# A three-layer decoder block on eight cores: fewer groups for the second half's factor products, the bias by transfers, new orders

## The chip, the cores and the metric

One Trainium2 chip, all 8 cores, each with half of one of four sequences. Nothing is exchanged between cores. The metric is the device time of the slowest core in microseconds; lower is better.

## The reference

With `LN` a layer norm without weights, per sequence of 1,024 tokens of width 1,024:

```python
# layer 1: gated scan;  a, b: [1024, 64]
a = tanh(LN(x) @ Wa.T + ba);  b = tanh(LN(x) @ Wb.T + bb)
h[t] = a[t] * h[t-1] + b[t]
x = x + LN(x) + h @ Wout.T + bout
# layer 2: attention weights from a context alone;  ctx: [1024, 512]
q = ctx @ Wq.T + bq;  k = ctx @ Wk.T + bk
x = x + LN(x) @ softmax(q @ k.T, axis=-1).T
# layer 3: eight factors, applied to the same input and summed
x = x + (LN(x) @ factors[0..7]).sum(over factors) / sqrt(8) + bias
```

## The kernel before

**Tiles and data.** A core owns 4 token tiles of 128 (`OWN`), kept as f32 in `rows[:, t, :]`, and also reads the first 4 tiles of its sequence (`front`) for the scan. Large products run in f16 as high and low parts, three products for each pair (`products`, line 724: high by high, high by low, low by high). The sum over the eight factors is taken ahead of the product: `f_sum` holds it in 8 pieces (half `h` of the columns, piece `a` of the rows; 128 x 1,024 elements each), and each piece grows by 7 additions of 512 KB that come from HBM.

**How the factors are summed.** Pieces (0,3) and (1,0) are summed by accumulating transfers that GpSimd issues (`add_factors`, line 336), two chains side by side, each issue waiting for the last transfer of its own chain. The other six pieces are loaded into staging buffers by SyncE (line 273) and added by VectorE (`add_staged`, line 608), 42 additions in a fixed order, piece by piece. There are 11 staging buffers: 7 are parts of tensors that are no longer used by then, 4 are their own (`stage`). `STAGE_OF[n]` names the buffer of addition `n`; SyncE waits until the addition that used the buffer before is done.

**Scaling.** Pieces are turned into f16 high and low parts with a common power of two for each group of pieces (`GROUPS`). For a group: ScalarE takes the largest magnitude of each piece (`factors_max`, line 486), VectorE reduces and spreads it (`largest_spread`, lines 621 and 623), TensorE transposes that (`spread_largest`, line 817), VectorE works out the scale in six small steps (`scale`, lines 629 to 639), ScalarE makes the high part (`high_factors`, line 498), VectorE the low part (`low_factors`, line 658). The first half of the columns is one group of four pieces. The second half is four groups of one piece.

**Products of layer 3.** `ffn(t, g, first, last)` runs the products of tile `t` with group `g` into a PSUM bank `F<t><g>`; one piece is 6 products of 512 columns. `result(t, g)` (line 669) on VectorE adds the bank, scaled, to `rows`. The last tile's last group is made in two halves of 256 columns (`last_product`, `last_result`, line 680), so that its first half can be stored sooner. Outputs are stored once the last group of a half is in (line 283).

**Norms.** For the norms of layers 2 and 3, a tile passes through `mean` (GpSimd), `square` (ScalarE, line 392), `deviation` (GpSimd, lines 311 to 322), `normalise_x1` or `normalise_x2` (ScalarE, line 364), the turn on TensorE (`turn_xn2`, `turn_xn3`, line 718), then the high part (ScalarE, lines 464 and 468) and the low part (VectorE, lines 575 and 588). `attend(t, h, ..)` multiplies with the probabilities, which are made by `energies`, `energy_max`, `exponentials`, `inverse`, `divide`, `turn_probs`, `high_probs` and `low_probs` (line 552), eight row blocks of them. `attended(t, h)` (line 583) adds the result to `rows`.

**The bias.** It is loaded into all 128 partitions of `fbias_all` behind the last staged load. GpSimd adds it to each tile of `rows` (`add_bias`, line 342) once that tile's third norm has been read (`xn3_ready`), and `result` waits for it (`bias_added`).

**Order.** There are no loops over tiles that set the order: each engine's block ends in a long list of calls, written out, and each engine works through its own list in order, waiting on semaphores. `BANKS` lists for each of the 8 PSUM banks who uses it in turn; a user waits until the one before it in the list has been read. SyncE's queue is: inputs, factors, bias, stores.

## Time and profile before

| | us |
|---|---|
| median of 3 runs | 193.93 |
| the three runs | 191.86, 193.93, 204.55 |
| the profiled execution | 191.91 |
| its span (slowest core, core 3) | 190.4 |
| spans of the eight cores | 185.1 to 190.4 |
| granted clock of the cores, mean | 0.952 to 0.984 |

The profile is of one execution. The span reaches from the first to the last instruction of a core, and the 1.5 us between it and the execution's time lie around it. Busy times of TensorE are modelled from its pipelined products.

### The profile page before, as it was taken

How to read it: one execution, taken by the hardware profiler on the slowest of the kernel's cores; microseconds unless marked ns; L12 is line 12 of the kernel's file. 1: busy time of each engine (PE TensorE's matmuls, PEld its weight loads, DVE VectorE, ACT ScalarE, POOL GpSimd, SP SyncE). 2: the span in 40 equal slices, each digit the busy share in tenths (PEclk: the TensorE clock that was granted, in tenths of full speed). 3: DMA queues.
4: the chain of work that ended last, by engine and by line, in shares of the span. 5: the costliest groups of instructions: out<-in, count | busy, mean ns of one | idle time of the engine just before them, and what ended most of it. 6: DMA issues, size and time to landing. Idle time of an engine off the chain costs nothing.

```text
span 190.4 us, 2751 instructions; the slowest of 8 cores (185.1 to 190.4 us)
## 1 busy us (share of the span) xinstructions
PE 164.2 (86%) x718; PEld 84.1 (44%) x718; DVE 141.7 (74%) x217; ACT 102.4 (54%) x122; POOL 52.4 (28%) x77
## 2 busy tenths in 40 slices
PE   6999769777999877778598999999989699799992
PEld 6543454354444532344473445354534254333441
DVE  1006757664999979998099958899999759997843
ACT  0005897799997979594982087955216422002200
POOL 1001415601111122848201134005003999000000
PEclk9998889999998889999999999999999999999987
DMA  4989999999999999999999999999870000510015
GB/s 88 268 274 346 301 366 329 317 276 279 318 275 308 287 306 278 318 300 291 303 272 324 302 309 315 362 337 305 241 223 12 0 0 0 166 58 2 0 56 164
DMA packets 13966, 44.15 MB, mean 232 GB/s; under 512 B 1680, under 2 KB 2448, under 8 KB 13952
## 3 DMA queue, kind: packets, MB, share of 16 engines
q1 hardware_dynamic: 11936, 36.64, 57.9%
q0 software_dynamic: 2016, 7.34, 19.6%
q8 instruction: 6, 0.10, 0.2%
q14 instruction: 8, 0.07, 0.1%
HBM read 41.88 MB, written 2.10 MB: 231 GB/s over the span
## 4 chain that ended last, share of the span: by engine, by line
PE 29%; DMA 27%; issue 12%; DVE 10%; POOL 7%; ACT 7%; SPq 5%; DVEq 0%; POOLq 0%; ACTq 0%
PE ps L724 26%; DMA f_sum<-f_in 20%; DMA rows<-x_in 7%; POOL rstd L314 3%; DVE stats L526 3%; PE ps L718 3%; DVE f_sum L608 2%; ACT front L364 2%; SPq L249 2%; SPq L253 2%; POOL shift L322 2%; ACT f_first L498 1%; POOL spread L311 1%; POOL f_sum L336 1%; SPq L248 1%
## 5 line engine op out<-in xcount | busy, mean ns | idle before, releaser
L724 PE MATMUL ps<-pt_hi,turned_b 128*128 128x512 f16 x128 | 40.3, 379 | 2.1 <-DVE turned_b L575 1.2
L608 DVE TENSOR_TENSOR f_sum<-f_sum,stage 128x1024 f32<-128x1024 f32 x20 | 26.6, 1328 | 0.4
L724 PE MATMUL ps<-f_sum,turned_a 128*128 128x512 f16 (+1 forms) x102 | 22.9, 379 | 1.9 <-DVE rows L669 1.6
L724 PE MATMUL ps<-pt_lo,turned_b 128*128 128x512 f16 x64 | 24.3, 379 | 0.0
L336 POOL DMA_DIRECT2D f_sum<-f_in x14 | 12.4, 908 | 42.3 <-DMA f_sum<-f_in 39.5
L724 PE MATMUL ps<-f_first,turned_a 128*128 128x512 f16 x96 | 21.6, 379 | 0.7 <-DVE f_first L658 0.7
L724 PEld LDWEIGHTS ps<-pt_hi,turned_b 128*128 128x128 f16 x128 | 12.6, 98 | 16.5 <-issue 2.8
L314 POOL TENSOR_TENSOR rstd<-spread,minus_half 128x1 f32<-128x1 f32 x16 | 11.8, 738 | 25.4 <-DVE spread L533 24.2
L718 PE MATMUL ps<-ident,front 128*128 128x128 f32 x96 | 13.1, 285 | 4.7 <-ACT front L364 4.7
L757 PE MATMUL ps<-kT,qT 128*128 128x512 f32 x32 | 15.8, 628 | 1.6 <-DVE rows L570 1.6
L776 PE MATMUL ps<-turned_a,wabT 128*128 128x512 f32 x32 | 15.5, 608 | 1.7 <-ACT turned_a L432 1.7
L669 DVE SCALAR_TENSOR_TENSOR rows<-ps,w_s,rows 128x512 f32<-128x512 f32 x19 | 13.8, 747 | 3.6 <-PE ps L724 3.1
L724 PEld LDWEIGHTS ps<-f_sum,turned_a 128*128 128x128 f16 x102 | 9.7, 100 | 14.9 <-issue 7.4
L392 ACT ACTIVATE front<-rows,minus_mean 128x1024 f32<-128x1024 f32 x8 | 9.2, 1145 | 12.0 <-POOL minus_mean L303 10.9
L734 PE MATMUL ps<-turned_b,wqkT 128*128 128x512 f32 x32 | 15.6, 645 | 0.0
L364 ACT ACTIVATE front<-rows,shift,rstd 128x1024 f32<-128x1024 f32 x8 | 9.9, 1238 | 10.1 <-POOL shift L322 10.1
L718 PEld LDWEIGHTS ps<-ident,front 128*128 128x128 f32 x96 | 11.3, 146 | 9.1 <-issue 8.7
L526 DVE BATCH_NORM_STATS2 stats<-front 128x6 f32<-128x512 f32 x8 | 5.1, 685 | 13.6 <-DMA front<-x_in 13.6
L724 PEld LDWEIGHTS ps<-f_first,turned_a 128*128 128x128 f16 x96 | 9.3, 98 | 11.7 <-issue 1.2
L498 ACT ACTIVATE f_sum<-f_sum,w_s 128x1024 f16<-128x1024 f32 x4 | 4.6, 1148 | 18.4 <-DVE w_s L639 12.0
L486 ACT ACTIVATE woutT<-f_sum 128x1024 f32<-128x1024 f32 x8 | 8.4, 1053 | 10.8 <-DVE f_sum L608 10.6
L718 PE MATMUL ps<-ident,probs 128*128 128x128 f32 x64 | 8.8, 287 | 3.8 <-ACT probs L419 3.1
(88 smaller groups left out, 268.9 us busy)
## 6 DMA issues: line engine op xcount, KB each, us to landing
stage<-f_in SPq DMA_DIRECT2D x20, 512.0 KB, 12.5
f_sum<-f_in POOLq DMA_DIRECT2D x14, 512.0 KB, 9.2
front<-f_in SPq DMA_DIRECT2D x9, 512.0 KB, 12.0
f_sum<-f_in SPq DMA_DIRECT2D x8, 512.0 KB, 17.0
turned_b<-ctx_in SPq DMA_DIRECT2D x8, 256.0 KB, 6.2
front<-x_in SPq DMA_DIRECT2D x4, 512.0 KB, 9.8
rows<-x_in SPq DMA_DIRECT2D x4, 512.0 KB, 14.5
probs<-f_in SPq DMA_DIRECT2D x4, 512.0 KB, 9.4
```

Of the source, the lines that this page charges most:

```text
L314: gp.tensor_tensor(rstd[:, n:n + 1], spread[:, n:n + 1], minus_half[:, :], ALU.pow).then_inc(ln_rstd, 1)
L336: gp.dma_start(f_piece(h, a), f_in[h, a, r], accum_op=ALU.add).then_inc(f_added[h, a], 16)
L364: return nc.scalar.activation(dst, src, ACT.Identity, bias=shift[:, n:n + 1], scale=rstd[:, n:n + 1])
L392: nc.scalar.activation(front[:, t % 2, :], rows[:, t, :], ACT.Square, bias=minus_mean[:, n:n + 1], accum_out=squares[:, n:n + 1]).then_inc ...
L526: V.bn_stats(stats[:, n, 6 * h:6 * h + 6], src[:, h * HALF:(h + 1) * HALF]).then_inc(ln_parts, 1)
L608: V.tensor_tensor(f_piece(h, a), f_piece(h, a), staged(n), ALU.add)\
L669: V.scalar_tensor_tensor(rows[:, t, at], bank(f"F{t}{g}"), w_s[:, FACTORS + g, 3:4], rows[:, t, at], ALU.mult, ALU.add).then_inc(out_ready, 1)
L718: last = nc.tensor.transpose(pair(event)[:, k * P:(k + 1) * P], src[:, k * P:(k + 1) * P], ident[:, :])
L724: done = mm(ps, stationary(a), moving(b), start=first and n == 0, stop=last and n == 2)
L734: last = mm(pair(f"Q{h}")[:, i * HALF:(i + 1) * HALF], wqkT[:, k, i, :], ctxT[:, h, k, :], start=k == 0, stop=k == KC - 1)
L757: last = mm(pair(f"E{m}")[:, h * HALF:(h + 1) * HALF], qT[:, m * P:(m + 1) * P], kT[:, h * HALF:(h + 1) * HALF], start=True, stop=True)
L776: done = mm(bank(f"G{g}"), wabT[:, k, :], xn1T[:, k, :], start=k == 0, stop=k == KD - 1)
```

## The change

- `GROUPS`: the second half's pieces form two groups of two pieces (0 and 1; 2 and 3) in place of four of one. So there are three scales for layer 3 and not five, 12 banks of results to read (the last in two halves) and not 20, and the last tile's last group has four row blocks and not two.
- The bias is no longer loaded and added on GpSimd. `add_bias(t)` issues, from GpSimd's queue, a transfer that reads the bias once for each partition and accumulates into `rows[:, t, :]`. Each tile has its own semaphore. `add_bias(0)` to `(3)` are spread between the `mean`s and `deviation`s of the third norm; before, they stood behind the last one.
- The room of `fbias_all` becomes a fifth own staging buffer, the twelfth in all; `STAGE_OF` is new.
- The lists of GpSimd, ScalarE, VectorE and TensorE and the list of banks are new.

Lines without a change are left out here:

```diff
...
-OWN_STAGES, STAGES = 4, 11
+OWN_STAGES, STAGES = 5, 12
...
-GROUPS = [(0, 0, 4), (1, 0, 1), (1, 1, 2), (1, 2, 3), (1, 3, 4)]
+GROUPS = [(0, 0, 4), (1, 0, 2), (1, 2, 4)]
...
-BANKS = ("Q0 X0 X1 E0 X5 E1 E3 E5 M1 M2 E6 P5 P7 Z0 Z1 Z2 Z3".split(),
-         "Q0 X0 X1 E0 X5 E1 E3 E5 M1 M2 E6 P5 P7 Z0 Z1 Z2 Z3".split(),
-         "Q1 X4 X7 P0 E4 M0 P4 Y1 P6 F01 F31 F22 S5 F23".split(),
-         "Q1 X4 X7 P0 E4 M0 P4 Y1 P6 F30 F21 F12 F32 F13 F33".split(),
-         "X2 X6 P2 M3 E7 Y2 Y3 S3 F20".split(),
-         "X2 X6 G1 P2 M3 E7 Y2 Y3 S2 F00 F35".split(),
-         "X3 S0 E2 P1 P3 Y0 A10 A11 S1 A21 A31 S4 F14 F34".split(),
-         "X3 G0 E2 P1 P3 Y0 A00 A01 A20 A30 F10 F11 F02 F03 F04 F24".split())
+BANKS = ("Q0 X0 X1 E1 X5 P0 E3 E4 M1 P4 P5 P6 Y2 Y3 Z0 Z1 Z2 Z3".split(),
+         "Q0 X0 X1 E1 X5 P0 E3 E4 M1 P4 P5 P6 Y2 Y3 Z0 Z1 Z2 Z3".split(),
+         "Q1 E0 X6 P1 P3 M0 M3 Y0 A10 A11 A21 A31 F20 F01 S3".split(),
+         "Q1 E0 X6 P1 P3 M0 M3 Y0 A00 A01 A20 S1 A30 F10 F30 F11".split(),
+         "X2 X4 E2 P2 E5 M2 E7 P7".split(),
+         "X2 X4 E2 P2 E5 M2 E7 P7".split(),
+         "X3 S0 X7 E6 Y1 S2 F31 F12 F32".split(),
+         "X3 G0 X7 G1 E6 Y1 F00 F21 F02 F22 F33".split())
...
-STAGE_OF = [7, 8, 9, 10, 5, 6, 7, 8, 9, 10, 5, 6, 4, 7, 8, 9, 10, 0, 1, 5, 6, 4, 7, 2, 3, 8, 9, 10, 0, 1, 5, 6, 4, 7,
-            2, 3, 8, 9, 10, 0, 1, 5]
+STAGE_OF = [7, 8, 9, 10, 11, 5, 6, 7, 8, 9, 10, 11, 5, 4, 6, 7, 0, 1, 8, 9, 10, 11, 5, 4, 2, 3, 6, 7, 0, 1, 8, 9, 10,
+            11, 5, 4, 2, 3, 6, 7, 0, 1]
...
-        fbias_all = sb("fbias_all", [P, D])
...
-        wab_loaded, wout_loaded, fbias_loaded = sem("wab_loaded"), sem("wout_loaded"), sem("fbias_loaded")
+        wab_loaded, wout_loaded = sem("wab_loaded"), sem("wout_loaded")
...
-        attend_done, attend_read, x2_ready, bias_added = (
-            sem("attend_done"), sem("attend_read"), sem("x2_ready"), sem("bias_added"))
+        attend_done, attend_read, x2_ready = sem("attend_done"), sem("attend_read"), sem("x2_ready")
+        bias_added = sems("bias_added", OWN)
...
-            sp.dma_start(fbias_all[:, :], fbias_in.partition_broadcast(P)).then_inc(fbias_loaded, 16)
...
-                gp.wait_ge(fbias_loaded, 16)
+
-                gp.tensor_tensor(rows[:, t, :], rows[:, t, :], fbias_all[:, :], ALU.add).then_inc(bias_added, 1)
+                gp.dma_start(rows[:, t, :], fbias_in.partition_broadcast(P), accum_op=ALU.add)\
+                  .then_inc(bias_added[t], 16)
-            deviation(7), add_factors(8), mean(0), mean(1), add_factors(1), deviation(8), deviation(9), add_factors(1)
-            mean(2), mean(3), add_factors(1), deviation(10), deviation(11), add_factors(3), mean(4), deviation(12)
-            mean(5), deviation(13), mean(6), deviation(14), mean(7), deviation(15), add_bias(0), add_bias(1)
-            add_bias(2), add_bias(3)
+            deviation(7), add_factors(8), mean(0), add_factors(1), mean(1), deviation(8), mean(2), mean(3)
+            deviation(9), add_factors(3), deviation(10), deviation(11), add_factors(2), mean(4), deviation(12)
+            mean(5), add_bias(0), deviation(13), add_bias(1), mean(6), deviation(14), add_bias(2), mean(7)
+            deviation(15), add_bias(3)
...
-            normalise_x(3), keep_xn1(1), keep_xn1(2), keep_xn1(3), project(3), normalise_x(4), normalise_x(5)
-            normalise_x(6), normalise_x(7), residual(0), exponentials(0), residual(1), divide(0), residual(2)
-            residual(3), keep_xn1(4), keep_xn1(5), tanh(0), keep_xn1(6), keep_xn1(7), high_mixer(), exponentials(1)
-            exponentials(2), high_probs(0), divide(1), divide(2), high_probs(1), exponentials(3), tanh(1)
-            factors_max(0, 0), divide(3), high_states(), exponentials(4), exponentials(5), divide(4), high_probs(2)
-            square(0), square(1), high_probs(3), high_probs(4), divide(5), normalise_x1(0), normalise_x1(1)
-            high_xn2(0), square(2), square(3), high_xn2(1), exponentials(6), normalise_x1(2), normalise_x1(3)
-            divide(6), factors_max(0, 1), exponentials(7), high_probs(5), divide(7), high_xn2(2), high_probs(6)
-            high_probs(7), high_xn2(3), square(4), factors_max(0, 2), factors_max(0, 3), factors_max(1, 0)
-            normalise_x2(0), square(5), high_xn3(0), high_factors(0, 0), high_factors(0, 1), high_factors(0, 2)
-            normalise_x2(1), high_factors(0, 3), high_xn3(1), square(6), factors_max(1, 1), normalise_x2(2)
-            high_xn3(2), high_factors(1, 0), high_factors(1, 1), square(7), normalise_x2(3), factors_max(1, 2)
-            high_xn3(3), high_factors(1, 2), factors_max(1, 3), high_factors(1, 3)
+            normalise_x(3), project(3), keep_xn1(1), keep_xn1(2), keep_xn1(3), normalise_x(4), normalise_x(5)
+            normalise_x(6), exponentials(0), exponentials(1), divide(0), normalise_x(7), divide(1), high_mixer()
+            tanh(0), keep_xn1(4), keep_xn1(5), keep_xn1(6), keep_xn1(7), residual(0), high_probs(0), exponentials(2)
+            residual(1), divide(2), residual(2), residual(3), high_probs(1), exponentials(3), high_probs(2), divide(3)
+            tanh(1), factors_max(0, 0), high_probs(3), high_states(), exponentials(4), exponentials(5), divide(4)
+            square(0), square(1), normalise_x1(0), high_probs(4), divide(5), high_xn2(0), normalise_x1(1)
+            exponentials(6), exponentials(7), high_probs(5), divide(6), divide(7), high_xn2(1), square(2)
+            high_probs(6), square(3), high_probs(7), factors_max(0, 1), normalise_x1(2), normalise_x1(3), high_xn2(2)
+            high_xn2(3), square(4), normalise_x2(0), factors_max(0, 2), factors_max(0, 3), high_xn3(0)
+            factors_max(1, 0), square(5), high_factors(0, 0), normalise_x2(1), high_factors(0, 1), high_factors(0, 2)
+            high_factors(0, 3), high_xn3(1), square(6), factors_max(1, 1), normalise_x2(2), high_xn3(2)
+            high_factors(1, 0), high_factors(1, 1), square(7), normalise_x2(3), factors_max(1, 2), high_xn3(3)
+            factors_max(1, 3), high_factors(1, 2), high_factors(1, 3)
...
-                dve.wait_ge(bias_added, t + 1)
+                dve.wait_ge(bias_added[t], 16)
...
-                dve.wait_ge(bias_added, t + 1)
+                dve.wait_ge(bias_added[t], 16)
...
-            xn1_statistics(5), xn1_statistics(6), xn1_statistics(7), mixer_max(), largest_spread(0), energy_max(0)
-            inverse(0), add_staged(2), scale(0), scan(0), add_staged(1), energy_max(1), energy_max(2), add_staged(1)
-            low_mixer(), inverse(1), inverse(2), add_staged(1), energy_max(3), low_probs(0), add_staged(1)
-            low_probs(1), add_staged(1), inverse(3), scan(1), energy_max(4), energy_max(5), low_states()
-            add_staged(1), inverse(4), first_result(0), inverse(5), first_result(1), low_probs(2), add_staged(1)
-            first_result(2), add_staged(1), first_result(3), low_probs(3), add_staged(1), low_probs(4), add_staged(1)
-            low_xn2(0), energy_max(6), energy_max(7), low_xn2(1), inverse(6), add_staged(2), attended(0, 0)
-            inverse(7), low_probs(5), add_staged(1), low_xn2(2), low_probs(6), add_staged(1), low_probs(7)
-            attended(1, 0), add_staged(1), low_xn2(3), add_staged(2), attended(0, 1), add_staged(2), attended(1, 1)
-            add_staged(1), largest_spread(1), add_staged(1), scale(1), add_staged(1), largest_spread(2), low_xn3(0)
-            add_staged(1), scale(2), add_staged(1), attended(2, 0), add_staged(1), attended(2, 1), low_xn3(1)
-            add_staged(2), low_factors(0, 0), low_factors(0, 1), attended(3, 0), add_staged(1), low_factors(0, 2)
-            add_staged(1), low_xn3(2), add_staged(1), largest_spread(3), add_staged(1), low_factors(0, 3), scale(3)
-            attended(3, 1), add_staged(1), low_factors(1, 0), low_factors(1, 1), add_staged(3), low_xn3(3)
-            largest_spread(4), add_staged(1), scale(4), result(0, 0), result(1, 0), result(2, 0), low_factors(1, 2)
-            add_staged(1), result(3, 0), add_staged(1), result(0, 1), result(1, 1), add_staged(1), result(2, 1)
-            add_staged(1), result(3, 1), result(0, 2), result(1, 2), largest_spread(5), result(2, 2), result(3, 2)
-            scale(5), result(0, 3), result(1, 3), low_factors(1, 3), result(2, 3), result(3, 3), result(0, 4)
-            result(1, 4), result(2, 4), last_result(0), last_result(1)
+            xn1_statistics(5), xn1_statistics(6), xn1_statistics(7), energy_max(0), energy_max(1), mixer_max()
+            inverse(0), largest_spread(0), inverse(1), scale(0), add_staged(2), low_mixer(), scan(0), add_staged(1)
+            energy_max(2), add_staged(1), low_probs(0), inverse(2), add_staged(1), energy_max(3), add_staged(1)
+            low_probs(1), inverse(3), add_staged(1), low_probs(2), scan(1), energy_max(4), low_probs(3), low_states()
+            energy_max(5), inverse(4), add_staged(1), first_result(0), first_result(1), first_result(2)
+            first_result(3), add_staged(1), inverse(5), energy_max(6), energy_max(7), low_probs(4), low_xn2(0)
+            add_staged(1), inverse(6), add_staged(1), inverse(7), add_staged(1), low_probs(5), add_staged(1)
+            low_xn2(1), add_staged(1), low_probs(6), attended(0, 0), low_probs(7), add_staged(1), low_xn2(2)
+            attended(1, 0), add_staged(1), low_xn2(3), add_staged(1), attended(0, 1), add_staged(3), attended(1, 1)
+            add_staged(2), largest_spread(1), add_staged(1), attended(2, 0), low_xn3(0), scale(1), add_staged(2)
+            low_factors(0, 0), low_factors(0, 1), low_factors(0, 2), low_factors(0, 3), low_xn3(1), add_staged(1)
+            attended(2, 1), add_staged(1), attended(3, 0), add_staged(3), largest_spread(2), add_staged(1)
+            result(0, 0), add_staged(1), scale(2), add_staged(1), attended(3, 1), low_xn3(2), low_factors(1, 0)
+            low_factors(1, 1), add_staged(1), result(1, 0), add_staged(3), low_xn3(3), add_staged(1), result(2, 0)
+            add_staged(4), result(3, 0), largest_spread(3), result(0, 1), scale(3), result(1, 1), low_factors(1, 2)
+            result(2, 1), low_factors(1, 3), result(3, 1), result(0, 2), result(1, 2), result(2, 2), last_result(0)
+            last_result(1)
...
-            turn_xn1(3), gates(0, 0, 0), energies(0), gates(0, 1, 1), turn_xn1(4), gates(0, 2, 2), turn_xn1(5)
-            gates(0, 3, 3), turn_xn1(6), spread_largest(0), turn_xn1(7), energies(1), energies(2), gates(1, 0, 0)
-            turn_probs(0), gates(1, 1, 1), energies(3), gates(1, 2, 2), turn_probs(1), gates(1, 3, 3), energies(4)
-            energies(5), turn_probs(2), turn_probs(3), mixer(0), mixer(1), turn_probs(4), mixer(2), mixer(3)
-            energies(6), energies(7), turn_xn2(0), turn_xn2(1), attend(0, 0, 0, 2), turn_probs(5), attend(0, 0, 3, 3)
-            turn_probs(6), attend(1, 0, 0, 0), turn_xn2(2), attend(1, 0, 1, 1), turn_probs(7), attend(1, 0, 2, 2)
-            turn_xn2(3), attend(1, 0, 3, 3), attend(0, 1, 0, 3), attend(1, 1, 0, 3), attend(2, 0, 0, 1)
-            spread_largest(1), attend(2, 0, 2, 2), turn_xn3(0), attend(2, 0, 3, 3), attend(2, 1, 0, 0)
-            spread_largest(2), attend(2, 1, 1, 2), turn_xn3(1), attend(2, 1, 3, 3), attend(3, 0, 0, 3)
-            attend(3, 1, 0, 0), ffn(0, 0, 0, 0), turn_xn3(2), ffn(0, 0, 1, 1), attend(3, 1, 1, 1), ffn(0, 0, 2, 2)
-            attend(3, 1, 2, 2), spread_largest(3), attend(3, 1, 3, 3), ffn(0, 0, 3, 3), ffn(1, 0, 0, 3)
-            ffn(2, 0, 0, 0), turn_xn3(3), ffn(2, 0, 1, 3), spread_largest(4), ffn(3, 0, 0, 3), ffn(0, 1, 0, 0)
-            ffn(1, 1, 0, 0), ffn(2, 1, 0, 0), ffn(3, 1, 0, 0), ffn(0, 2, 0, 0), ffn(1, 2, 0, 0), ffn(2, 2, 0, 0)
-            ffn(3, 2, 0, 0), spread_largest(5), ffn(0, 3, 0, 0), ffn(1, 3, 0, 0), ffn(2, 3, 0, 0), ffn(3, 3, 0, 0)
-            ffn(0, 4, 0, 0), ffn(1, 4, 0, 0), ffn(2, 4, 0, 0), last_product(0), last_product(1)
+            turn_xn1(3), energies(0), energies(1), gates(0, 0, 0), turn_xn1(4), gates(0, 1, 1), spread_largest(0)
+            turn_xn1(5), gates(0, 2, 2), turn_xn1(6), gates(0, 3, 3), turn_xn1(7), energies(2), turn_probs(0)
+            turn_probs(1), gates(1, 0, 1), energies(3), gates(1, 2, 2), turn_probs(2), gates(1, 3, 3), energies(4)
+            turn_probs(3), energies(5), energies(6), mixer(0), mixer(1), mixer(2), mixer(3), turn_probs(4)
+            energies(7), turn_xn2(0), turn_probs(5), attend(0, 0, 0, 0), turn_xn2(1), attend(0, 0, 1, 2)
+            turn_probs(6), attend(0, 0, 3, 3), turn_probs(7), attend(1, 0, 0, 2), turn_xn2(2), attend(1, 0, 3, 3)
+            attend(0, 1, 0, 0), turn_xn2(3), attend(0, 1, 1, 3), attend(1, 1, 0, 3), attend(2, 0, 0, 1), turn_xn3(0)
+            attend(2, 0, 2, 3), attend(2, 1, 0, 0), spread_largest(1), attend(2, 1, 1, 3), attend(3, 0, 0, 0)
+            turn_xn3(1), attend(3, 0, 1, 1), ffn(0, 0, 0, 0), attend(3, 0, 2, 2), ffn(0, 0, 1, 1), attend(3, 0, 3, 3)
+            attend(3, 1, 0, 0), ffn(0, 0, 2, 2), attend(3, 1, 1, 1), ffn(0, 0, 3, 3), ffn(1, 0, 0, 0)
+            spread_largest(2), attend(3, 1, 2, 2), turn_xn3(2), attend(3, 1, 3, 3), ffn(1, 0, 1, 3), ffn(2, 0, 0, 1)
+            turn_xn3(3), ffn(2, 0, 2, 3), ffn(3, 0, 0, 3), ffn(0, 1, 0, 1), ffn(1, 1, 0, 0), spread_largest(3)
+            ffn(1, 1, 1, 1), ffn(2, 1, 0, 1), ffn(3, 1, 0, 1), ffn(0, 2, 0, 1), ffn(1, 2, 0, 1), ffn(2, 2, 0, 1)
+            last_product(0), last_product(1)
```

## Rows read from the trace of the kernel before

**Rows 1.** The page: busy us, share of the span, instructions of each engine.

```profile
PE 164.2 (86%) x718; PEld 84.1 (44%) x718; DVE 141.7 (74%) x217; ACT 102.4 (54%) x122; POOL 52.4 (28%) x77
```

**Rows 2.** Busy by stage: PE, PEld, DVE, ACT, POOL, clock, DMA share, GB/s.

```profile
107.60:130.00 22.40, 21.94 (x111) 10.80 (x110) 18.64 (x36) 16.14 (x21) 6.09 (x11) 1.00 1.01 334
130.00:150.00 20.00, 19.27 (x93) 8.90 (x91) 19.35 (x27) 6.30 (x8) 5.60 (x6) 1.00 0.55 160
150.00:162.10 12.10, 10.30 (x53) 5.25 (x53) 8.65 (x15) 4.46 (x5) 11.53 (x5) 1.00 0.00 0
162.10:180.50 18.40, 16.45 (x74) 6.53 (x73) 16.84 (x27) 2.30 (x3) 0.00 (x0) 1.00 0.20 58
180.50:187.00 6.50, 6.39 (x31) 3.09 (x29) 3.72 (x6) 0.00 (x0) 0.00 (x0) 0.83 0.21 81
```

**Rows 3.** Timeline of TensorE, 80 to 103 us: start, length, line, [idle before].

```profile
81.03 1.06 PE L718 MATMUL ps<-ident,front 128*128 128x128 f32 x8 [1.04 <-ACT front L364]
83.27 0.38 PE L724 MATMUL ps<-pt_hi,turned_b 128*128 128x512 f16 x1 [1.18 <-DVE turned_b L575]
...
92.59 1.06 PE L718 MATMUL ps<-ident,probs 128*128 128x128 f32 x8 [3.11 <-ACT probs L419]
...
102.36 0.38 PE L724 MATMUL ps<-pt_hi,turned_b 128*128 128x512 f16 x1 [0.91 <-DVE pt_lo L552]
```

**Rows 4.** Timeline of GpSimd, 71 to 77 us.

```profile
71.26 0.21 POOL L299 TENSOR_SCALAR minus_mean<-row_total 128x1 f32<-128x1 f32 x1 [1.03 <-DVE rows L570]
74.78 0.90 POOL L336 DMA_DIRECT2D f_sum<-f_in  x1 [3.31 <-DMA f_sum<-f_in]
...
76.09 0.57 POOL L314 TENSOR_TENSOR rstd<-spread,minus_half 128x1 f32<-128x1 f32 x1
```

**Rows 5.** Timeline, 142 to 167 us, TensorE.

```profile
142.21 7.93 PE L724 MATMUL ps<-f_first,turned_a 128*128 128x512 f16 x36 [0.73 <-DVE f_first L658]
...
151.93 1.06 PE L718 MATMUL ps<-ident,front 128*128 128x128 f32 x8 [1.80 <-ACT front L364]
...
166.05 1.46 PE L724 MATMUL ps<-f_sum,turned_a 128*128 128x512 f16 x6 [1.30 <-DVE rows L669]
```

**Rows 6.** Timeline, 144 to 171 us, VectorE and GpSimd.

```profile
144.00 0.08 DVE L583 DVE_READ_ACCUMULATOR rows<-ps,rows 128x1 f32 x1
...
147.81 1.37 POOL L314 TENSOR_TENSOR rstd<-spread,minus_half 128x1 f32<-128x1 f32 x1
...
150.21 11.32 POOL L342 TENSOR_TENSOR rows<-rows,fbias_all 128x1024 f32<-128x1024 f32 x4
...
155.94 3.38 DVE L608 TENSOR_TENSOR f_sum<-f_sum,stage 128x1024 f32<-128x1024 f32 x1
...
169.86 1.21 DVE L608 TENSOR_TENSOR f_sum<-f_sum,front 128x1024 f32<-128x1024 f32 x1
```

**Rows 7.** The page, costliest groups: busy, mean ns of one | idle before.

```profile
L608 DVE TENSOR_TENSOR f_sum<-f_sum,stage 128x1024 f32<-128x1024 f32 x20 | 26.6, 1328 | 0.4
...
L336 POOL DMA_DIRECT2D f_sum<-f_in x14 | 12.4, 908 | 42.3 <-DMA f_sum<-f_in 39.5
...
L669 DVE SCALAR_TENSOR_TENSOR rows<-ps,w_s,rows 128x512 f32<-128x512 f32 x19 | 13.8, 747 | 3.6 <-PE ps L724 3.1
...
L364 ACT ACTIVATE front<-rows,shift,rstd 128x1024 f32<-128x1024 f32 x8 | 9.9, 1238 | 10.1 <-POOL shift L322 10.1
```

**Rows 8.** The page: a queue's packets, MB and share; issues, KB, us to landing.

```profile
q0 software_dynamic: 2016, 7.34, 19.6%
...
f_sum<-f_in POOLq DMA_DIRECT2D x14, 512.0 KB, 9.2
```

**Rows 9.** Groups of TensorE by form, 175 to 191 us: the narrow products.

```profile
L724 PE MATMUL ps<-f_sum,turned_a 128*128 128x256 f16 x12 | 1.7, 306 | 0.0
```

**Rows 10.** Timeline, VectorE: first and last step of the last `scale`.

```profile
175.98 0.28 DVE L629 TENSOR_REDUCE w_most<-ps 128x1 f32<-128x128 f32 x1
...
177.20 0.16 DVE L639 RECIPROCAL w_s<-w_s 128x1 f32<-128x1 f32 x1
```

## The prediction

> **What bounds the kernel now.** I read the share of each engine first, then the busy time by stage, then the gaps of TensorE and what ended each, and last the queues of the two engines that ended them. The reader should see in this order: TensorE is busy 86% of the span [rows 1]; from 107.6 us on it is close to full: to 130 us it lacks 0.5 us, to 150 us 0.7 us, to 162 us 1.8 us, to 180.5 us 2.0 us, and behind its last product at 187 us lies a tail of 3.4 us to the end of the span [rows 2]. VectorE is as full as TensorE in two of these stages, and that will matter. So the end is set by a queue of products that TensorE works off in a fixed order, and the change can give time back only where that queue stands still, or where it becomes shorter. From 79 us on these stops are few enough to list:
>
> - 1.04, 1.18, 3.11 and 0.91 us between 80 and 103 us, together 6.2 us, ended by ScalarE's normalised tile, VectorE's low part of it, ScalarE's divided probabilities and VectorE's low part of them [rows 3];
> - 0.73 us at 142 us, for a low part of the factors; 1.80 us at 150 us, for the last turned tile of the third norm; 1.30 us at 165 us, for a bank that a `result` on VectorE had not read yet [rows 5].
>
> **What cannot move.** The first products of the attention wait for token tile 0's second norm, `deviation(8)` on GpSimd. It stands behind the ninth `add_factors`, and that one waits until the seventh accumulating transfer has landed: GpSimd issued it at 74.78 us after 3.31 us of waiting, though `mean(1)` had run at 71.26 us and the rest of `deviation(8)` takes 1.4 us once it may start [rows 4]. After the change the ninth issue is still ahead of `deviation(8)`, with the same two chains of accumulates, each transfer about 9.2 us from issue to landing [rows 8]. What the new order does before 75 us (the energies ahead of the gates, `project(3)` ahead of three copies, which takes away a stop of TensorE near 28 us) therefore ends in this wait. I count it as nothing: its cover is the accumulate chain. If the chain should run faster or slower by some us, this cover moves with it and the whole rest too.
>
> **Stage one, 79 to 107.5 us.** Here I walked the new lists by hand with the measured lengths (ScalarE up to 1.24 us, for a normalised tile, VectorE 1.2 us for 1,024 columns and 0.75 for 512 [rows 7]). `mean(1)` now stands behind the ninth `add_factors`, so `square(1)` starts at 76 and not at 71.6 us, but `normalise_x1(0)` comes out at 77.3 us as before. Behind it ScalarE has in a row: `high_probs(4)`, `divide(5)`, `high_xn2(0)`, `normalise_x1(1)`, `exponentials(6)` and `(7)`, `high_probs(5)`, `divide(6)`, `divide(7)`. TensorE, at `turn_xn2(0)` by 78.6 us, then waits 1.2 us for `turn_probs(5)` (bank of P4, read by `low_probs(4)` at 80.7), 1.2 us for the low part of tile 0 (82.8), and 1.3 us at `turn_xn2(2)`, for `normalise_x1(2)` at 95.9. `divide(6)` costs 3.11 us now, since ScalarE has two normalised tiles ahead of it that wait on GpSimd [rows 3]; it moves ahead of them, and it and `divide(7)` come before their turn. 6.2 - 3.7 = 2.5 us, and 0.4 us from the earlier start: about 3 us. Bounds: nothing (if the three stops come out as long as the old four) and 6 us (if they vanish).
>
> **Stage two, 107.5 to 162 us.** The same products; two of the four `spread_largest` transposes fall away here. One costs 0.13 us by the eight of a turned tile (1.06 us [rows 5]), and more for changing over; I take 0.3 us each, 0.6 us. The stop of 1.80 us at `turn_xn3(3)` stays. It is a chain: `attended(3,1)` ends 144.07, mean, square, deviation, normalise, and the turn starts at 151.93, 7.9 us later [rows 5, 6]. In the new order the turn has one more quarter of products ahead of it (1.3 us) but `attended(3,1)` comes out no earlier against the queue, so I get a stop of 2.2 to 2.8 us. The 0.73 us at 142 us goes, since `low_factors(0,3)` comes 15 us earlier in the walk, and so does most of the 0.5 us lacking before 130. Lost: up to 1.0 us at the turn. Sum: 0.6 + 0.7 + 0.5 - 1.0 = 0.8 us gained.
>
> **Stage three, 162 us to the end.** Before: four groups of 24 products. After: two groups of 48, where the last tile's last group comes as 24 narrow products and not as 12. A narrow one costs 1.7/12 = 0.14 us against 7.93/36 = 0.22 us for a whole one [rows 5, 9]. Six products become twelve narrow ones in addition to those of before: 12 x 0.14 - 6 x 0.22 = 0.4 us lost. What goes: one transpose of 0.3 us (the fourth and fifth of the old ones for the third of the new), and of the 2.0 us lacking [rows 2] all but some tenths, 1.8 us, if VectorE keeps up. That it does is the crux. VectorE loses here and in stage two: 8 of 20 `result`s at 0.75 us = 6.0 us [rows 7]; two scales with their spread, 1.4 us each for the chain from 175.98 to 177.36 [rows 10] and about 0.5 us ahead of it, 3.8 us; one add that took 3.38 us where 1.22 is usual, 2.2 us, since GpSimd ran its four bias adds just then, 150.21 to 161.5 us [rows 6]. By my walk the 42nd add ends at 159.5 us (before: 171.0 [rows 6]), `result(3,0)` at 160.2, just before TensorE wants that bank for `ffn(1,1)` at 160.8; `largest_spread(3)` is done at 160.8 and wanted at 162. So about 1 us of air. The granted clock was 0.83 in the last 6.5 us of this core [rows 2], which costs 6.5 x 0.17 = 1.1 us; the engine was busy throughout when it fell, so I leave it in. Gained: 0.3 + 1.8 - 0.4 = 1.7 us, and 0.3 us for what the clock takes less of a shorter stretch: 2.0 us.  The tail of 3.4 us (last half result, last store) stays.
>
> **The other edits.** The bias by accumulating transfers: GpSimd's 4 adds of 2.83 us go, 4 issues of 0.91 us come [rows 6, 7], and one plain load goes. Behind `add_bias(t)`, which waits for `xn3_ready`, stand the next `deviation` or `mean`; each of these is wanted later than that event (for t=0 at about 112 us: `deviation(13)` waits for a square until 117). The four new transfers move 2 MB more, three of them while the transfer engines are full. The 14 accumulates of factors take 19.6% of 190.4 us [rows 8], 2.7 us each of all 16 engines, so the stream of factors ends up to 8 us later, about 147 us; the walk adds the last 512 KB at 158 us. Hidden, by 10 us. The last bias transfer is issued at about 149 us and read at 159.5; an accumulate in full traffic lands in 9.2 us [rows 8], in an empty one sooner. The twelfth buffer and the new stage order let a transfer start one or two adds sooner; VectorE never waits for a staged load in the trace, so: nothing. Lower bound of all this: a loss of 3 us, if accumulates slow down on the deeper stream; no gain.
>
> The Trainium skill ("SBUF — State Buffer", section on two separate sides) calls the port pair of VectorE and GpSimd an exclusive lock, held for a whole instruction, also where a VectorE operation has two SBUF inputs and the GpSimd one reads SBUF. The 3.38 us add agrees with it. By that rule alone up to four bias adds could each hold up a VectorE add for their whole 2.8 us, 11 us; the trace shows one such case, so the sum has 2.2 us of VectorE time.
>
> **The sum.** 3 + 0.8 + 2.0 = 5.8 us off the span of 190.4: 184.6. The profiled execution took 191.9, 1.5 us more than its span, so 186.1. The median of the runs shown is 193.93, 2.0 us above that execution; I take half of this and forecast 187.0.
>
> **Rivals.**
> - *The start of the attention eats the gain* (no change). ScalarE's list from 76 to 95 us has no idle time in my walk. If the seventh accumulate lands 2 us later, or two stops grow to their old size, stage one gives nothing and only 2.8 us stay: about 190. For it: ScalarE's queue is in order and `normalise_x1(1)` comes 2 us later than now. Against: the 3.11 us stop has its division moved ahead of what blocked it. 0.20.
> - *VectorE is late for the one large group* (slower). All 42 adds must be in before the last two pieces get their scale; before, three groups could run first. Behind `spread_largest(3)` TensorE has 78 products, 78 x 0.22 + 0.7 = 17.9 us, and 1.1 us of slow clock. The span stays 190.4 if the last add ends at 166; if it ends at 171.0 as before [rows 6], the end is 4.8 us later than now: about 197. For it: VectorE is 97% full from 130 to 150 us [rows 2] and has only 1 us of air at the end. Against: 12 us of its work are gone or moved behind the last add. It decides from 6.5 us of lateness. 0.12.
> - *The transfers* (no change, or a little slower). The bias transfers delay the two accumulate chains or land after 159.5 us; each us late goes to the end, 3 us are lost: 190. For it: the 16 engines are full to 130 us and 0.55 of the time to 150 [rows 2]. Against: 10 us of cover. 0.08. The Trainium skill (same page, the box on VectorE blocking transfers issued by GpSimd) says that GpSimd can't write descriptors while VectorE runs in a two-port mode; that would lengthen these issues. The 14 issues took 0.91 us in the mean amid VectorE's adds [rows 7], so the trace bears out no such loss.
> - *More than I count*: the chain to `turn_xn3(3)` keeps up because GpSimd's small operations (1.37 us for one that takes 0.57 elsewhere [rows 4, 6]) get shorter, and stage one loses all stops: 183. 0.12.
> - My forecast, 185 to 189: 0.48.
>
> Faster by over 2%: 0.48 + 0.12 = 0.60; within 2%, about what a measurement of this kernel can tell from no change: 0.28; slower: 0.12. The range reaches from the best case, 182.5, to short of the slow one, 194.5.
>
> **What the profile after would show.** Right: the ninth `add_factors` near 75 us; TensorE's stops between 79 and 104 us sum to under 4.5 us; the last `f_sum` add ends near 160 us; one stop of 2 to 3 us at the last turn of the third norm; none over 0.5 us behind it; no `DVE` add above 1.3 us. Wrong: a gap before `spread_largest(3)` or before `ffn(1,1)` ended by VectorE (late adds); a stop before `turn_xn2(0)` longer than 5.5 us (accumulates late); a `result` waiting for a transfer of `rows`.

## The result, and the profile after

| | before | after |
|---|---|---|
| median of the runs | 193.56 us (4 runs, 191.86 to 204.55) | 187.35 us (4 runs, 186.77 to 189.81) |
| ratio | | 0.967, 95% interval 0.962 to 0.972 |
| profiled execution, span of the slowest core | 191.9 us, 190.4 us | 187.57 us, 186.1 us |

The change makes the kernel 3.3% faster. Forecast were 187.0 us and a span of 184.6. The total came out, its terms less so, and they are what the experiments are about.

In most of the later executions the granted clock read about 0.84 over the span on some pairs of cores and 0.95 or more on the others, whatever the kernel, and the slowest core, which sets a run's time, was then one of the former, so cores of one clock are compared with each other there.

The page of the kernel after, engines and costliest groups (columns as in [rows 1, 7, 8]):

```profile
PE 169.2 (91%) x722; PEld 88.2 (47%) x722; DVE 132.6 (71%) x193; ACT 101.9 (55%) x122; POOL 42.6 (23%) x77
...
q0 software_dynamic: 2592, 9.44, 26.2%
...
L607 DVE TENSOR_TENSOR f_sum<-f_sum,stage 128x1024 f32<-128x1024 f32 x21 | 25.6, 1220 | 0.9 <-issue 0.3
...
L668 DVE SCALAR_TENSOR_TENSOR rows<-ps,w_s,rows 128x512 f32<-128x512 f32 x11 | 8.2, 747 | 6.2 <-PE ps L721 6.2
...
f_sum<-f_in POOLq DMA_DIRECT2D x14, 512.0 KB, 9.3
```

VectorE lost 9.1 us of work and GpSimd 9.8 us, against [rows 1]: eight `result`s, two scales, four bias adds. The staged adds went from 1,328 to 1,220 ns in the mean [rows 7], and none took over 1.23 us, so no add was held up any more. The 2 MB of bias show in the software queue (9.44 instead of 7.34 MB, 26.2% instead of 19.6% [rows 8]), and an accumulate of factors still lands in 9.3 us. TensorE is busy for 5 us *longer* than before, with nearly the same products. That is the first thing the forecast did not have.

Busy by stage, kernel after, slowest core (columns as in [rows 2]; the third to last number is the granted clock, the next the share of the transfer engines):

```profile
80.00:105.00 25.00, 21.96 (x115) 13.48 (x116) 19.99 (x22) 20.31 (x25) 8.88 (x16) 0.86 1.04 285
107.60:130.00 22.40, 22.40 (x114) 11.07 (x113) 19.24 (x29) 14.17 (x18) 6.99 (x10) 1.00 1.01 307
130.00:150.00 20.00, 20.00 (x89) 9.25 (x88) 19.06 (x30) 7.86 (x10) 7.19 (x9) 0.90 0.98 271
150.00:162.10 12.10, 12.10 (x58) 5.86 (x57) 11.41 (x11) 3.42 (x4) 1.05 (x2) 0.93 0.37 98
162.10:180.50 18.40, 18.11 (x88) 8.35 (x87) 9.63 (x19) 3.34 (x4) 0.00 (x0) 1.00 0.12 44
180.50:187.00 6.50, 2.23 (x21) 1.70 (x18) 1.57 (x3) 0.00 (x0) 0.00 (x0) 0.86 0.23 82
```

The first of these stages in the kernel before:

```profile
80.00:105.00 25.00, 18.77 (x109) 11.12 (x110) 19.10 (x22) 17.43 (x22) 9.15 (x13) 1.00 1.04 296
```

From 80 to 105 us TensorE stands still for 3.0 us where it did for 6.2, as forecast. But the profile counts only six matmuls more (115 for 109): the granted clock was 0.86 in the mean and not 1.00. From 107.6 us on there is no idle time at all up to 162 us, and 0.3 us behind it, where [rows 2] lack 0.5, 0.7, 1.8 and 2.0 us. The transfer engines are full to 150 us (0.98, before 0.55): the bias went into the air that the stream of factors had.

TensorE's timeline of the kernel after, with every stop from 79 us on, and the products behind the last one:

```profile
81.66 1.07 PE L715 MATMUL ps<-ident,front 128*128 128x128 f32 x8 [1.99 <-ACT front L363]
...
83.83 1.94 PE L715 MATMUL ps<-ident,probs 128*128 128x128 f32 x8 [1.10 <-DVE pt_lo L551]
...
103.19 1.06 PE L715 MATMUL ps<-ident,front 128*128 128x128 f32 x8 [0.20 <-issue]
...
165.56 0.30 PE L814 MATMUL ps<-ident,w_spread 128*128 128x128 f32 x1 [0.29 <-DVE rows L668]
165.70 17.03 PE L721 MATMUL ps<-f_sum,turned_a 128*128 128x512 f16 x90
```

Of the forecast stops, those at `turn_xn2(0)` and `turn_probs(5)` are there (1.99 and 1.10 us), that at `turn_xn2(2)` is gone. `spread_largest(3)` waits 0.29 us for the `result` in front of its scale. Behind it the engine runs without a gap to the end.

Where the clock fell, from the same core in steps of 2 us:

```profile
82.00:84.00 2.00, 0.90 (x8) 0.69 (x7) 1.35 (x2) 2.00 (x3) 0.86 (x1) 0.70 1.05 301
84.00:86.00 2.00, 1.93 (x9) 1.51 (x9) 1.73 (x2) 2.00 (x3) 0.41 (x1) 0.50 0.97 289
86.00:88.00 2.00, 2.00 (x6) 0.65 (x5) 1.66 (x3) 2.00 (x5) 0.45 (x1) 0.50 1.08 311
88.00:90.00 2.00, 2.00 (x11) 1.74 (x10) 1.97 (x4) 2.00 (x3) 0.00 (x0) 0.60 1.06 227
```

The clock was still 1.00 from 80 to 82 us, while the engine stood still. Behind the two stops it runs at 1.2 GHz (0.50) until about 89 us; six matmuls fit between 86 and 88 us. Busy time by the missing share, row by row, is 0.30 x 0.90 + 0.50 x 1.93 + 0.50 x 2.00 + 0.40 x 2.00 = 3.0 us of products at full clock that were not done. That is as much as the shorter stops gave. Behind the 3.11 us stop of the kernel before [rows 3] the same stage shows 1.00 throughout on that core. In the kernel after it fell on all eight cores, for 3 to 7 us; before, on three of them (1, 5 and 7), for some 3 us.

VectorE's timeline in the kernel after, from its last addition to `f_sum` on:

```profile
161.48 1.23 DVE L607 TENSOR_TENSOR f_sum<-f_sum,kT 128x1024 f32<-128x1024 f32 x1
162.62 0.74 DVE L668 SCALAR_TENSOR_TENSOR rows<-ps,w_s,rows 128x512 f32<-128x512 f32 x1
164.10 0.15 DVE L620 TENSOR_REDUCE w_most<-w_most 128x1 f32<-128x2 f32 x1 [0.74 <-ACT woutT L485]
...
164.57 0.74 DVE L668 SCALAR_TENSOR_TENSOR rows<-ps,w_s,rows 128x512 f32<-128x512 f32 x1
```

The 42nd add ends at 162.7 us and `result(3,0)` at 163.4. Then VectorE waits 0.74 us until ScalarE has the largest magnitude of that last piece, reduces and spreads it, and makes `result(0,1)` until 165.3. Only then is the bank free that `spread_largest(3)` takes at 165.56.

GpSimd's timeline in the kernel after, at the ninth `add_factors` and at the last bias transfer:

```profile
66.74 0.86 POOL L334 DMA_DIRECT2D f_sum<-f_in  x1 [4.37 <-DMA f_sum<-f_in]
...
75.23 0.22 POOL L297 TENSOR_SCALAR minus_mean<-row_total 128x1 f32<-128x1 f32 x1 [3.87 <-DVE rows L569]
76.58 0.90 POOL L334 DMA_DIRECT2D f_sum<-f_in  x1 [1.12 <-DVE rows L569]
...
152.00 0.92 POOL L340 DMA_DIRECT2D rows<-fbias_in  x1 [1.88 <-ACT front L363]
```

The ninth issue is at 76.58 us here, and between 74.4 and 76.6 us over the eight cores. The view names VectorE's `first_result` for the 1.12 us before it, but `add_factors` waits for nothing but the transfer before it in its own chain. That is the seventh, issued at 66.74 us; it landed 9.3 us later, at 76.0, and the ninth leaves half a microsecond behind it. On the other cores, too, the ninth leaves 0.5 to 0.7 us behind that landing; on cores 0 and 1 `mean(0)` ends only 0.26 us ahead of it. The last bias transfer leaves at 152.0 us and lands 5.4 us later, 5 us before `result(3,0)` needs it.

### The profile page after: what moved, and what is told of

It is laid out like the page before. It is cut to its first block, busy times and chain, and to the rows that moved or that the text cites. A ratio compares the mean times of both kernels' runs of the same rounds, so it can differ in the third digit from the quotient of the medians.

```text
span 186.1 us, 2670 instructions; the slowest of 8 cores (182.5 to 186.1 us)
## 1 busy us (share of the span) xinstructions
PE 169.2 (91%) x722; PEld 88.2 (47%) x722; DVE 132.6 (71%) x193; ACT 101.9 (55%) x122; POOL 42.6 (23%) x77
## 3 DMA queue, kind: packets, MB, share of 16 engines
q0 software_dynamic: 2592, 9.44, 26.2%
## 4 chain that ended last, share of the span: by engine, by line
PE 46%; DMA 28%; DVE 8%; issue 6%; SPq 6%; POOL 2%; ACT 2%; DVEq 0%; POOLq 0%; ACTq 0%
PE ps L721 40%; DMA f_sum<-f_in 20%; DMA rows<-x_in 8%; PE ps L715 6%; DVE f_sum L607 3%; DVE stats L525 3%; SPq L248 2%; SPq L252 1%; SPq L247 1%; DVE pt_lo L551 1%; POOL rstd L312 1%; ACT woutT L485 1%; POOL shift L320 1%; ACT turned_a L467 1%; ACT pt_hi L423 1%
## 5 line engine op out<-in xcount | busy, mean ns | idle before, releaser
L721 PE MATMUL ps<-pt_hi,turned_b 128*128 128x512 f16 x128 | 41.8, 390 | 0.1
L607 DVE TENSOR_TENSOR f_sum<-f_sum,stage 128x1024 f32<-128x1024 f32 x21 | 25.6, 1220 | 0.9 <-issue 0.3
L721 PE MATMUL ps<-f_first,turned_a 128*128 128x512 f16 x96 | 23.5, 401 | 0.0
L721 PE MATMUL ps<-f_sum,turned_a 128*128 128x512 f16 (+1 forms) x108 | 21.1, 355 | 0.0
L312 POOL TENSOR_TENSOR rstd<-spread,minus_half 128x1 f32<-128x1 f32 x16 | 11.8, 738 | 27.4 <-DVE spread L532 26.2
L715 PE MATMUL ps<-ident,front 128*128 128x128 f32 x96 | 14.1, 299 | 3.7 <-ACT front L363 3.5
L773 PE MATMUL ps<-turned_a,wabT 128*128 128x512 f32 x32 | 17.4, 677 | 0.0
L715 PEld LDWEIGHTS ps<-ident,front 128*128 128x128 f32 x96 | 12.4, 155 | 8.5 <-issue 8.1
L668 DVE SCALAR_TENSOR_TENSOR rows<-ps,w_s,rows 128x512 f32<-128x512 f32 x11 | 8.2, 747 | 6.2 <-PE ps L721 6.2
L541 DVE TENSOR_REDUCE neg_max<-ps 128x1 f32<-128x1024 f32 x8 | 9.5, 1213 | 2.4 <-PE ps L754 2.4
L551 DVE SCALAR_TENSOR_TENSOR pt_lo<-ps,pt_hi 128x1024 f16<-128x1024 f32 x8 | 9.8, 1222 | 1.7 <-ACT pt_hi L423 1.7
```

The source lines that it names most:

```text
L312: gp.tensor_tensor(rstd[:, n:n + 1], spread[:, n:n + 1], minus_half[:, :], ALU.pow).then_inc(ln_rstd, 1)
L551: V.scalar_tensor_tensor(pt_lo[:, :, cols_m], blocks(pair(f"P{m}")[:, :]), PROB_SCALE, pt_hi[:, :, cols_m], ALU.mult, ALU.subtract).then_i ...
L607: V.tensor_tensor(f_piece(h, a), f_piece(h, a), staged(n), ALU.add)\
L715: last = nc.tensor.transpose(pair(event)[:, k * P:(k + 1) * P], src[:, k * P:(k + 1) * P], ident[:, :])
L721: done = mm(ps, stationary(a), moving(b), start=first and n == 0, stop=last and n == 2)
L773: done = mm(bank(f"G{g}"), wabT[:, k, :], xn1T[:, k, :], start=k == 0, stop=k == KD - 1)
```

## The experiments

A core of the low clock reads 0.81 for most of its span. In the profiles it rose to 0.98 or more from about 173 us on in some of these cores and stayed at 0.81 in others, and the latter took 3 to 4 us longer (medians: `bufs11` 200.4 us against 196.0, `before_dma_bias` 200.95 against 197.75). Where spans at the low clock are compared below, they are of cores in which it rose, and beside them stands the median of all low-clock cores in all executions, which mixes both kinds.

### One half of the orders each

`new_front` is the kernel after up to `attend(1,1)`, `attended(1,1)`, `high_xn2(3)` and the last `add_factors`, and the kernel before behind them (four groups, bias added by GpSimd, 11 buffers); VectorE has one more `add_staged(1)` behind the seam so that all 42 are made. `new_back` is the other half: old orders to the seam, then the new ones with two groups and bias transfers.

```diff
 new_front:
-GROUPS = [(0, 0, 4), (1, 0, 2), (1, 2, 4)]
+GROUPS = [(0, 0, 4), (1, 0, 1), (1, 1, 2), (1, 2, 3), (1, 3, 4)]
 (lists of the five engines and BANKS behind the seam: those of before)
 new_back:
-GROUPS = [(0, 0, 4), (1, 0, 1), (1, 1, 2), (1, 2, 3), (1, 3, 4)]
+GROUPS = [(0, 0, 4), (1, 0, 2), (1, 2, 4)]
 (lists and BANKS behind the seam, and add_bias: those of after)
```

> The kernel before with the new orders of all four engines up to the attention's fourth group of products (attend(1,1), attended(1,1), high_xn2(3), and on GpSimd up to the last add_factors), and the old orders, four groups, GpSimd's bias adds and eleven buffers behind it. Stage theory (the terms of the prediction stand side by side): 3 us less than the kernel before, ratio 0.984, and the last turn of layer 2's norm about 2 us earlier for the same products done. Rival, the clock takes the front's gain back (the stage from 60 to 100 us has a granted clock of 0.83 to 0.87 after the change, 0.89 to 1.00 before): 1.5 us less or nothing, ratio 0.992 to 1.0. Rival, the old back part absorbs it, since VectorE's adds and not TensorE set its pace: ratio 1.0 with a longer stop at the last turned tile of layer 3's norm.

> The kernel before up to attend(1,1), and the new orders, two groups and accumulating bias transfers behind it; eleven staging buffers with the old assignment. Stage theory: the two later terms of the prediction, 0.8 + 2.0 = 2.8 us less than the kernel before, ratio 0.985. By the traces of before and after the back part gives more (162 us to the last product: 24.3 us before and 21.6 us after in the median of the cores; and 1.2 us ahead of it): 3.9 us, ratio 0.980. Rival, front and back only work together, since the new back's VectorE list is one addition behind and starts later here: ratio 0.995 or more.

Measured: before 202.75 us; `new_front` 206.68, ratio 1.015 (1.010 to 1.021); `new_back` 201.81, ratio 0.984 (0.973 to 0.995). Spans of low-clock cores: before 199.7 (`before_again` below), `new_front` 201.7, `new_back` 197.4, the kernel after 195.3 (`after_again`). So the new front alone *costs* 2.0 us, the new back alone gains 2.3, and both together 4.4. In all executions of this set the medians are 200.1 before, 202.1, 197.5, and 197.05 for `bufs11`, which has both halves: 2.0 lost, 2.6 and 3.05 gained. The two halves are no separate terms, and the prediction's 3 us for stage one is not what that half does by itself. Where it loses is in the seam. Core 0 of `new_front`, ScalarE, VectorE and TensorE:

```profile
117.73 1.06 ACT L486 ACTIVATE woutT<-f_sum 128x1024 f32<-128x1024 f32 x1 [4.93 <-DVE f_sum L608]
```

```profile
120.23 0.16 DVE L621 TENSOR_REDUCE w_most<-w_most 128x1 f32<-128x4 f32 x1 [1.32 <-ACT woutT L486]
```

```profile
120.92 0.33 PE L817 MATMUL ps<-ident,w_spread 128*128 128x128 f32 x1 [2.21 <-DVE w_spread L623]
```

The new front leaves VectorE one add behind. ScalarE's `factors_max` waits 4.93 us for it, `largest_spread(1)` waits for that, and `spread_largest(1)`, which the old list has early, stops TensorE for 2.21 us. The stop is there on all eight cores of `new_front`; the new back calls it later. It is about as long as what the front alone loses. No run moved this one call, so that it is the whole loss is not shown.

### The twelfth buffer, and the bias by GpSimd

`bufs11` is the kernel after with 11 staging buffers and the old `STAGE_OF`. `pool_bias` is that with the bias loaded behind staged load 24 and added by GpSimd, at the places in the list where the new kernel issues its transfers.

```diff
-OWN_STAGES, STAGES = 5, 12
+OWN_STAGES, STAGES = 4, 11
 pool_bias, beside it:
+                if n == 24:
+                    sp.dma_start(fbias_all[:, :], fbias_in.partition_broadcast(P)).then_inc(fbias_loaded, 16)
...
-                gp.dma_start(rows[:, t, :], fbias_in.partition_broadcast(P), accum_op=ALU.add)\
-                  .then_inc(bias_added[t], 16)
+                gp.tensor_tensor(rows[:, t, :], rows[:, t, :], fbias_all[:, :], ALU.add).then_inc(bias_added[t], 16)
```

> The changed kernel with eleven staging buffers and the old assignment. My theory: the twelfth buffer is worth nothing, since VectorE never waited for a staged load: ratio to the kernel before as that of the change, 0.967, within 0.3%. Rival, the new VectorE order takes additions faster and now needs the buffer: 1 us or more slower than the change, 0.972 and above, with VectorE's f_sum additions waiting for transfers.

> The changed kernel with eleven buffers and with the bias loaded once (behind the 24th staged load) and added on GpSimd, at the places of the list where the change has its transfers. Compared with the eleven-buffer kernel. My theory: GpSimd's four additions of 2.8 us hold up VectorE's additions (3.4 us in place of 1.2 for one in the trace of before) and its own small operations of the third norm behind them: 1 to 3 us slower, ratio 0.973 to 0.983. Rival, the additions are hidden as the transfers are, since TensorE sets the pace: ratio 0.967 to 0.969.

Measured: `bufs11` 202.42 us, ratio 0.983 (0.974 to 0.992); `pool_bias` 202.71, ratio 0.990 (0.984 to 0.996). From `turn_xn2(3)` to the first product with the second half, `bufs11` takes 66.95 us on the low-clock cores and so does the kernel after: the buffer is worth nothing, as counted. `pool_bias` takes 68.4 us, 1.4 us more, on all eight cores, and its spans on cores 2 to 5 are 1.45 us longer than those of `bufs11` (median 197.45 against 196.0); the median of all low-clock cores is 0.95 us longer (198.0 against 197.05). So some 1 to 1.4 us of the change are the bias transfers alone, in the new order and at this clock. What they take away can be read in `pool_bias`, core 3:

```profile
118.81 2.37 POOL L343 TENSOR_TENSOR rows<-rows,fbias_all 128x1024 f32<-128x1024 f32 x1
118.81 3.45 DVE L609 TENSOR_TENSOR f_sum<-f_sum,wabT 128x1024 f32<-128x1024 f32 x1
...
166.55 1.74 PE L723 MATMUL ps<-f_first,turned_a 128*128 128x512 f16 x6 [1.28 <-DVE turned_a L589]
```

Both start at 118.81 us; the VectorE add takes 3.45 us instead of 1.22. Two more of GpSimd's four adds lengthen one of VectorE's, and at 166 us a low part comes 1.28 us late on TensorE; all eight cores show the same. The Trainium skill ("SBUF — State Buffer", section on the two separate sides) says that a VectorE operation with two SBUF inputs and a GpSimd operation that reads SBUF exclude each other at the shared port pair for a whole instruction. With 3.45 = 2.37 + 1.08 the trace agrees. In the kernel before it was one add of 42 that showed it, on every core, and the sum had 2.2 us of VectorE time for it, on no path.

### Both kernels once more, the bias transfers alone, and a wait put in

`after_again` and `before_again` are the two kernels unchanged. `before_dma_bias` is the kernel before with only the bias by accumulating transfers, issued behind `mean(5)`, `deviation(13)`, `deviation(14)` and `deviation(15)`; the four adds stood behind `deviation(15)`. `pause` is the kernel after with two idle copies on ScalarE, and TensorE waits for them ahead of `attend(1,1)`.

```diff
 before_dma_bias:
-                gp.tensor_tensor(rows[:, t, :], rows[:, t, :], fbias_all[:, :], ALU.add).then_inc(bias_added, 1)
+                gp.dma_start(rows[:, t, :], fbias_in.partition_broadcast(P), accum_op=ALU.add)\
+                  .then_inc(bias_added[t], 16)
 pause:
+            def pause(n):
+                act.wait_ge(attend_done, 3)
+                for _ in range(n):
+                    nc.scalar.activation(woutT_all[:, :], woutT_all[:, :], ACT.Copy).then_inc(paused, 1)
+                    act.wait_ge(paused, _ + 1)
...
+            def wait_pause():
+                pe.wait_ge(paused, PAUSE)
```

> The changed kernel as it is, on the chip of this set of runs. In the last set the granted clock was 0.81 to 0.85 in the mean, where it was 0.95 to 0.98 in the trace of before and 0.92 to 0.95 in that of after, and the kernel before took 202.75 us. Theory of the clock: what the change gives depends on it. Under a clock as in the first runs 0.967; under 0.84 about 0.983, as the eleven-buffer kernel had, since the products, slower by a fifth, cover the stops that the change removes. Rival, the twelfth buffer makes the difference between 0.983 and 0.967: then 0.967 under any clock.

> The kernel before as it is, for its trace beside that of the changed kernel on one chip. Ratio 1. Theory of the clock, if it is granted at 0.84 or so: TensorE's stops behind 79 us sum to less than the 11 us of the first trace, about 5 us, with those at 142 and 150 us gone. Rival: the stops are as long as in the first trace and only the products are longer.

> The kernel before with one part of the change: the bias by four accumulating transfers, issued behind mean(5), deviation(13), deviation(14) and deviation(15). Orders, groups and the eleven buffers as before. My theory: it frees VectorE of one addition of 3.4 us in place of 1.2 us at 156 us, and TensorE waits for VectorE at 165 us (1.3 us), so 1.3 us less than before, ratio 0.993. Rival, the bias is hidden both ways: 1.000. Rival, the transfers cost: GpSimd's issues of 0.9 us and 2 MB more beside the factors delay the norms: 1.005 or more.

> The changed kernel with a stop of TensorE put in by hand between the third and the fourth group of the attention's products: ScalarE waits for the third, does two copies of 128 x 1,024 into a scratch tile that is unused then, and TensorE waits for them; some 2.5 us. Nothing else there is in a hurry. If TensorE's queue alone sets the end and its clock doesn't care: 2.5 us slower than the changed kernel, ratio to the kernel before 0.967 + 0.013 = 0.980 (or 0.996 under a clock of 0.84). Theory of the clock: a rest gives back clock behind it, so less than 2.5 us, 1 us or even nothing, with a higher granted clock in the 40 us behind the stop.

Medians of the slowest core: 202.52, 203.21, 203.65 and 205.09 us, beside 203.58 of the kernel before. The slowest core was one of the low clock in every one of these executions, and by it the kernel after is only 0.5% faster here, against 3.3% in the first executions. Where the time goes can be read from cores of one clock. Span and granted clock of each core, kernel after:

```profile
core 0: 184.5 us, clock 0.962
...
core 6: 195.2 us, clock 0.837
core 7: 195.4 us, clock 0.841
```

The kernel before:

```profile
core 3: 191.2 us, clock 0.973
core 4: 199.4 us, clock 0.843
core 5: 200.7 us, clock 0.837
```

Medians of the four cores of each kind: at the high clock 189.25 before and 183.45 after, 5.8 us or 3.1%; at the low clock 199.7 and 195.3, 4.4 us or 2.2%. In all executions of this set the medians are 189.6 and 183.55 at the high clock, 200.4 and 197.25 at the low one: 6.05 and 3.15 us. With slower products some of the stops are covered, and then there is less to remove: behind 110 us, TensorE's stops of 0.2 us and more in the kernel before sum to 1.4 to 1.7 us on the low-clock cores and to 4.7 to 4.9 us on the others.

With all four cores of a kind, the high-clock cores give the gain by stage. Times are starts in TensorE's timeline, medians of four cores:

| | before | after | what lies between |
|---|---|---|---|
| `turn_xn3(0)` | 116.8 us | 113.6 us | the new order has 1.6 us less work ahead of it: gain to here 1.6 us |
| first product with the second half | 162.0 | 158.5 | 3.5 us in all, so 1.9 us since |
| end of the last product | 186.1 | 180.05 | 24.1 us before, 21.5 after: 2.6 us |

The parts sum to 6.1 us, the spans give 5.8. Before, the second half alone took 24.1 us on these cores. In `before_dma_bias`, with the old groups and the old order, cores 2 and 3 (clock 0.99 and 0.98) take 22.1 us for it and have spans of 185.6 and 186.1 us, 3.4 us under before at 0.97 (in all executions 186.9 against 189.6, 2.7 us). TensorE of core 2 there, from 146 us on, every stop of over 0.2 us:

```profile
149.81 1.06 PE L716 MATMUL ps<-ident,front 128*128 128x128 f32 x8 [1.80 <-ACT front L362]
...
169.54 1.46 PE L722 MATMUL ps<-f_sum,turned_a 128*128 128x512 f16 x6 [0.25 <-issue]
```

VectorE of the same core, at the addition that took 3.38 us beside the bias adds in the kernel before [rows 6]:

```profile
153.69 1.22 DVE L606 TENSOR_TENSOR f_sum<-f_sum,stage 128x1024 f32<-128x1024 f32 x1
```

The only stop behind 162 us is 0.25 us, where [rows 5] had 1.30 and the stage lacked 2.0 [rows 2]. At the low clock the second half takes 22.2 us there instead of 23.7, and the span is 1.95 us shorter (197.75 against 199.7; in all executions 1.8 us, 198.6 against 200.4). So 1.5 to 2.0 of the 2.6 us of stage three can be had by the bias transfers alone (0.2 us of the 2.0 may be those two cores' higher clock). The rest is left to the two groups and the new orders; no run has the two groups without new orders, so what the groups give is not shown. The edit also brings the bias forward in GpSimd's list; that bringing the adds forward is not enough is shown by `pool_bias`, but only in the new order. The forecast counted this edit as nothing on TensorE's path and put the stops' removal down to the larger groups.

`pause`, TensorE of core 6:

```profile
107.05 0.43 PE L728 MATMUL ps<-pt_hi,turned_b 128*128 128x512 f16 x1
110.30 0.42 PE L728 MATMUL ps<-pt_hi,turned_b 128*128 128x512 f16 x1 [2.81 <-ACT woutT L376]
...
113.56 0.63 PE L728 MATMUL ps<-pt_lo,turned_b 128*128 128x512 f16 x1
113.99 1.06 PE L728 MATMUL ps<-pt_hi,turned_b 128*128 128x512 f16 x2
```

The stages of that core in `pause`:

```profile
109.00:111.00 2.00, 0.70 (x3) 0.35 (x4) 1.79 (x3) 1.80 (x2) 0.63 (x1) 0.81 1.03 406
111.00:113.00 2.00, 2.00 (x7) 0.78 (x6) 1.16 (x1) 0.23 (x2) 1.39 (x2) 0.63 1.00 322
113.00:115.00 2.00, 2.00 (x6) 0.76 (x5) 0.00 (x0) 1.24 (x1) 0.30 (x1) 0.50 1.00 307
```

The same core and stretch in the kernel after:

```profile
113.00:115.00 2.00, 2.00 (x9) 0.80 (x8) 0.32 (x1) 0.36 (x1) 1.23 (x3) 0.81 1.03 295
```

A stop of 2.81 us took the clock from 0.81 to 0.50 for some 3 us, and products that start 0.26 us apart at 0.81 start 0.43 us apart. All eight cores of `pause` show it. From `turn_xn2(3)` to `turn_xn3(0)` it lost 4.3 us (19.5 against 15.2): the stop and 1.5 us more. The span of this core is 1.9 us longer (197.1 against 195.2), that of cores 4 to 7 4.1 us in the median (199.4 against 195.3). In all executions it is 3.0 us at the low clock (200.25 against 197.25) and 2.45 at the high one (186.0 against 183.55), where there is no profile of it. The rival that a rest gives clock back later finds nothing here: from `turn_xn3(0)` to the first product with the second half this core takes 51.6 us, without the stop 51.7, and over its own stage the stop is dearer than its length.

### The stop at the first turn of the attention

`dev_max_first` moves GpSimd's ninth `add_factors` behind `deviation(8)`, and on VectorE the mixer's maximum ahead of the energies'. `fill` adds 11 products whose result is never read ahead of `turn_xn2(0)`, so that TensorE doesn't stand still. `fill_dev_max` has both, with 7 such products. `short_adds` cuts additions 34 to 39 to 16 columns, so the sums are incomplete.

```diff
 dev_max_first:
-            deviation(7), add_factors(8), mean(0), add_factors(1), mean(1), deviation(8), mean(2), mean(3)
+            deviation(7), add_factors(8), mean(0), mean(1), deviation(8), add_factors(1), mean(2), mean(3)
 fill:
+            def keep_busy(event):
+                banks_free(event)
+                for _ in range(FILL):
+                    mm(pair(event)[:, 0:HALF], mix_hs[:, 0, 0:P], mix_w[:, 0, 0:HALF], start=True, stop=True)
...
-            energies(7), turn_xn2(0), turn_probs(5), attend(0, 0, 0, 0), turn_xn2(1), attend(0, 0, 1, 2)
+            energies(7), keep_busy("Y0"), turn_xn2(0), turn_probs(5), attend(0, 0, 0, 0), turn_xn2(1)
 short_adds:
+                    w = 16 if SHORT[0] <= n < SHORT[1] else F_ROWS * HALF
```

> The changed kernel with two small moves. On GpSimd mean(1) and deviation(8) go ahead of the ninth add_factors. On VectorE mixer_max and largest_spread(0) go ahead of energy_max(0). In the traces of the changed kernel TensorE stops 2.7 to 3.8 us at turn_xn2(0) and 2.1 to 3.8 us at spread_largest(0), and behind the first of these its granted clock is 0.5 to 0.8 for some 8 us. My theory: the ninth add_factors is what holds the first, so 1.5 us less stop at turn_xn2(0) and some of the clock behind it: 2 us less than the changed kernel on cores of the same clock. Rival, only a shift: the accumulate chain or first_result on VectorE comes out as late, and the next wait takes it over: no change. Rival, the ninth accumulate itself, now later, delays piece (1,0) and (0,3): slower.

> The changed kernel with 11 idle products of 128x512 on TensorE right ahead of turn_xn2(0), from mix_hs and mix_w into the bank that the turn writes anyway. They fill 2.4 us of the stop there. Theory: the stop itself is what makes the granted clock fall behind it (in the run with a stop of 2.8 us put in, it fell to 0.62 for 5 us, and the stop cost 4.3 us): with the stop filled the clock stays up, 1 to 3 us less than the changed kernel on cores of the same clock, though more work is done. Rival, the clock falls for another reason (all products since 60 us, or what the neighbour does): no change, or 0.5 us slower where the filling is longer than the stop.

> The two moves of dev_max_first and 7 idle products. If the stop behind the ninth add_factors and the clock behind it are two separate losses: the best of the set, 3 us less than the changed kernel, ratio to the kernel before 0.950 under a high clock. If either alone takes away most: as the better of the two.

> The changed kernel with 6 of VectorE's last 8 additions (35th to 40th) cut to 16 columns, so the factors' sum is not complete in the last two pieces; some 6 us less for VectorE ahead of the last group. The prediction gave VectorE 1 us of air against TensorE there. Theory: TensorE's queue sets the end, so nothing but the 0.3 us stop at spread_largest(3) goes. Rival, VectorE sets it: 2 us less or more.

Whole runs: 202.26 (lowest 185.72), 202.27 (lowest 185.98) and 198.58 us (lowest 184.51), beside 204.02 of the kernel before. `short_adds` took 185.18 us with all cores at the high clock, so only its spans can be compared. Spans at the high clock, medians: `dev_max_first` 183.9, `fill` 183.75, `fill_dev_max` 183.15, `short_adds` 182.6; the kernel after 183.45.

`dev_max_first` moves the stops and gains nothing. On core 3:

```profile
80.45 1.06 PE L715 MATMUL ps<-ident,front 128*128 128x128 f32 x8 [0.40 <-ACT front L363]
...
83.94 1.06 PE L715 MATMUL ps<-ident,probs 128*128 128x128 f32 x8 [2.42 <-DVE pt_lo L551]
```

The turn waits 0.40 us, and the next stop has grown to 2.42. On the high-clock cores the stops here sum to 2.4 to 2.8 us, in the kernel after to 3.8 to 4.6, but `turn_xn2(3)` starts no sooner (median 101.1 us, kernel after 101.0) and the spans are as long.

`fill`, core 0:

```profile
80.00:85.00 5.00, 3.13 (x23) 2.05 (x21) 3.76 (x5) 5.00 (x7) 1.56 (x2) 1.00 1.05 315
85.00:90.00 5.00, 4.79 (x31) 3.01 (x30) 4.97 (x6) 5.00 (x7) 0.27 (x1) 1.00 1.05 266
```

The kernel after (`after_again`), core 0:

```profile
80.00:85.00 5.00, 3.14 (x17) 2.56 (x18) 3.35 (x4) 5.00 (x6) 1.83 (x4) 0.68 1.04 310
85.00:90.00 5.00, 5.00 (x20) 2.86 (x19) 4.63 (x7) 5.00 (x8) 0.53 (x1) 0.63 1.06 243
```

With the idle products ahead the clock stays at 1.00, and 54 products are done in these 10 us instead of 37. That is the case on cores 0 to 3 of `fill`, whose spans have a median of 182.55 us; on cores 4 to 7 the clock still fell (0.90 and 0.76 on core 4), and theirs is 184.35. From `turn_xn2(0)` to `turn_xn2(3)` they take 19.9 to 20.3 and 21.2 us, the kernel after 20.7 to 21.5. So the fall costs about 1 us of this stage once other waits have taken their part, not the 3 us that the products lose. In these profiles neither `fill` nor `fill_dev_max` differs from the kernel after by more than its own cores differ (182.4 to 184.5). In all executions the high-clock cores read 182.3 us in `fill_dev_max` (34 of them) and 183.55 in the kernel after (8, in the previous set of executions), so a gain of 1 us is possible, but no version is shown to beat it; the 3 us that were expected of both moves together are not there.

`short_adds`, TensorE of core 1:

```profile
163.11 0.30 PE L816 MATMUL ps<-ident,w_spread 128*128 128x128 f32 x1
```

The stop of 0.3 us at `spread_largest(3)` is gone, and from the first product of the second half to the last it takes 21.1 us instead of 21.5. The six adds take 0.17 us each instead of 1.22, 6.3 us less of VectorE time, and VectorE waits for TensorE there (1.68 us before `result(3,0)`). All that stage three had to give on that side was 0.4 us.

## Why the prediction was right or wrong, point by point

- **What cannot move: right.** The ninth `add_factors` came at 74.4 to 76.6 us (forecast near 75), 0.5 to 0.7 us behind the landing of the seventh transfer. On the slowest core `mean(0)` ahead of it had waited 3.87 us for VectorE's `first_result`, but was done 1.1 us before the ninth left. The cover is nearly double, though: on cores 0 and 1 VectorE's list gets there with the accumulate chain.
- **Stage one, 3 us: too much, 1.6 measured.** The stops came out as walked (3.3 us for 3.7). Two steps failed. The first is the size of the old stops. The 6.2 us before were those of the slowest core alone: over the eight cores the idle time from 80 to 105 us was 2.2 to 6.2 us before, median 4.3, and 1.0 to 3.0 after, median 2.0, so 2.3 us were to be had in the middle. The second is the price of a stop. That at `turn_xn2(0)` was counted at its length, while 3 to 7 us at 1.2 GHz follow it: the mean granted clock of this stage, over the eight cores, went from 0.97 to 0.89. Taking that fall away gives back about 1 us (`fill`).
- **Stage two, 0.8 us: too little, 1.9 measured.** The term that was off is the 1.0 us lost at `turn_xn3(3)`. That stop was forecast at 2.2 to 2.8 us; it was 1.55 us at the high clock, where it was 1.80 before, so 0.25 us were gained in place of 1.0 lost; it was absent on the profiled core, whose clock was 0.90 in this stage. Products that run slower cover a chain on other engines.
- **Stage three, 2.0 us: near, 2.6 measured, with the wrong owner.** The stops went from 2.0 to 0.3 us, as said. The sum counts one `spread_largest` too many: of five two fall away, both ahead of the second half and already in stage two, so the 0.3 us for one more here is not there. But `before_dma_bias` gets most of it with four groups kept: what made VectorE late before were GpSimd's adds beside it. The bias edit was priced at 2.2 us of VectorE time and nothing on the path; it was 1.5 to 2.0 us of this stage in the old order and some 1 to 1.4 in the new. It is the only edit that was shown to gain by itself; the buffer gave nothing, and groups and orders were not taken apart.
- **VectorE's air of 1 us: there was none.** The last add of the slowest core ended at 162.7 us and not at 159.5, and the stop of 0.29 us behind it is VectorE's: the gap before `spread_largest(3)` that the prediction had named as a sign of being wrong, only small. The walk also left out that ScalarE must read the last piece first (0.74 us of waiting). The rival *VectorE is late* had its point of decision far away, at 6.5 us of lateness, and 3.2 us cost next to nothing.
- **The other edits: the buffer and the landing right, the price of the bias not.** The buffer is worth nothing (66.95 us with and without). The bias transfers landed in 5.4 to 11.0 us on the slowest core, the last issued at 152.0 us, and no `result` waited for one. No add took over 1.23 us. What the transfers gain was put at nothing on TensorE's path, as said at stage three.
- **The sum: right by two errors that cancel.** 3 + 0.8 + 2.0 = 5.8 was forecast, 1.6 + 1.9 + 2.6 = 6.1 found, and the spans at the high clock differ by 5.8. In the first profile the slowest core gained only 4.3 us (190.4 to 186.1): its clock was 0.915, and the gain depends on the clock, 5.8 us at 0.97 and 4.4 at 0.84 (6.05 and 3.15 in all executions). That the median came out at 187.35 for a forecast of 187.0, with the span 1.5 us above its forecast, is luck too: the 1.0 us added for the spread of the runs was not needed, as the profiled execution of the kernel after took 187.57. The rival *the start of the attention eats the gain* is half true: stage one gave half of its term.

What stays open: how the gain splits between groups and orders, why the clock of some cores stood at 0.81 for most of a span, why it fell behind the stop at `turn_xn2(0)` and not behind the 3.11 us stop before the change, and what took it down on cores 4 to 7 of `fill`. None of these was tried.

## What to carry to other kernels

Read the size of a stop on all cores before it is a term of a sum; the slowest core is the one where it was long. Where two engines add in the same memory at the same time, count the lengthened instructions as lateness of everything behind them, and see whether a transfer can do one of the two. Orders of several engines are one object: half of a new order can cost what the whole gains.

## What the runs showed of the hardware

- A stop of TensorE of 2 to 3 us was often followed by 3 to 7 us at 1.2 GHz, in which products start 0.43 us apart, and not always: behind one of 3.11 us the clock stayed at 1.00. Put in on purpose at the low clock, 2.81 us cost 4.3 in its stage.
- On other cores the granted clock read 0.81 in every 2 us for most of the span, with products 0.26 us apart; the same kernel took 195.3 us there and 183.45 on cores at 0.97. This came in pairs of cores, not for all cores at once: in `after_again` 0.84 on cores 2, 3, 6 and 7 and 0.96 to 0.97 on the other four.
- An accumulating transfer of 512 KB, with the source broadcast to 128 partitions, landed in 10.3 us in the median on the slowest core and in 5.4 us when the other traffic had ebbed (5.2 to 12.6 us over all cores). It cost GpSimd 0.92 us where its own add cost 2.4 to 3.4 and VectorE up to 2.2 beside it.
